# Attention block with binned experts on one core: the expert weights split into 16-bit halves ahead of time

## The chip, the cores and the metric

One NeuronCore of a Trainium2 chip runs the whole kernel. Its engines are TensorE (PE), VectorE (DVE), ScalarE (ACT), GpSimd (POOL) and SyncE (SP), which here only issues DMAs. The metric is the device time of one execution in microseconds; lower is better.

## What is computed

The input is a map of 4096 tokens (64 x 64) with 512 channels. Cut to what matters:

```python
def _L0_ffn_ref(x, W):                       # W: 8 experts of 512 x 512
    mem = jnp.sum(x[..., 0][..., None] > BINS, axis=-1)      # 7 thresholds, 8 bins
    for k in range(8):
        out = out + (memf == k)[:, None] * (xf @ W[k])
...
x = x + _L0_conv_ref(_ln_c(x), w_qkv, rel_height, rel_width) # attention, 4 heads of 128, relative positions
t = _to_tokens(x)
t = t + _L0_ffn_ref(_ln_t(t), L0_ffn_W)
```

Each token goes through one expert only, chosen by its first normalised channel.

## The kernel before

Three functions follow one another, each a block of its own that starts when all engines have left the one before.

**project** (L97). Eight blocks of 512 tokens. A block has 12 outputs (q, k, v of four heads), each of 12 float32r matmuls into one of four PSUM banks, and behind outputs 1 to 4 the products with the relative embeddings (rel). ScalarE writes an output's high 16-bit half, VectorE its low half, SyncE's queue stores both. Between the outputs the next block's x is prepared: VectorE's statistics behind output 3, its normalisation behind output 6 (L413 to L425), TensorE's four turns (L288) behind outputs 7 to 10. There are four buffers for outputs and two for rel products; the next x is loaded at the end of a block. The stage's end waits for all stores (L268 on). The eight blocks are a loop over pairs and two written out.

**attend** (L528). Unrolled; 64 query blocks. TensorE is the busiest engine. Results go to `h1_dram` in 32 stores; SyncE waits for the last one at the end of the stage (`stored`, 16 for each).

**bin_experts** (L957). It routes the tokens and then runs 40 tiles of 128 rows, each with one expert.

Routing: the last statistics, then about 35 small steps of VectorE in order (`route_step`): bins, TensorE's two counting products, prefix sums over tiles (L1226) and over 8 bins (`ends`, L1240), starts (L1245), each token's place. Then `in_tile` (128 x 1280, L1267) and `in_lane` (128 x 4096, L1270) compare the place with all tile and lane numbers. GpSimd multiplies `in_tile` by the token numbers (`number_in_tile`, L1092), and 32 matmuls (L1161) turn the masks into a list of rows for each tile. VectorE copies a tile's list, GpSimd gathers the rows from `h1_dram` by an indirect DMA (L1099) and scatters the results (L1104).

Weights: SyncE loads the eight matrices (1 MB each, 32 bits) into `w_rest`; behind the third it waits for the row statistics and stores them (`norm`, 4096 pieces of 8 bytes, L1077). ScalarE rounds each matrix to `w_hi` (L1185). The remainders (`low_w`, L1052) are made by GpSimd for matrices 0, 1 and 7, by VectorE for 2 and 3 ahead of the slot lists and for 4 to 6 at tile 0.

Tiles: for tile j TensorE turns the rows of tile j + 1 (4 transposes, L1131), reads the tile's expert number into a register, and runs 12 matmuls of 512 columns: low x high, high x low, high x high for 4 channel chunks (L67 to L69). ScalarE copies the turned rows rounded (L1173), VectorE subtracts (L1303). VectorE adds the products to the rows (`res`, L1314) and normalises the rows of tile j + 2 (L1298). Four row buffers: GpSimd gathers tile j + 3 when the result of tile j - 1 is done. TensorE's order in a step is turn of j + 1, then products of j; VectorE's is result of j - 1, remainder of j + 1, rows of j + 2.

Of the kernel before, what the change touches and what calls it, by code (L numbers as in the profile page):

```python
# [50 lines left out]
Q_UP, KV_UP, REL_UP, P_UP, ROW_SHIFT = 8, 5, 14, 15, 21  # L51
MIN_WEIGHT = 2.0 ** -40
# [44 lines left out]
def project(nc, sem, x_t, w_qkv_t, rel_t, ident_in, ident, scales, q_dram, k_dram, v_dram, rel_dram, k_sb, q_sb, lw, lh,  # L97
            k_loaded, q_loaded, bias_loaded):
# [3 lines left out]
    NORM = 2 * TPB + 5 + TPB  # L102

    with ExitStack() as ctx:
# [24 lines left out]
        rel = [sb(f"p_rel{i}", [P, TPB, REL]) for i in range(2)]  # L129
        largest = sb("p_largest", [P, P])  # L130
# [37 lines left out]
        rel_stored = [sem(f"p_rel_stored{i}") for i in range(2)]  # L168

# [13 lines left out]
        with nc.Block() as block:  # L183

            def all_blocks(eng, one):


                with eng.Fori(0, NB // 2 - 1) as m:
                    one(m * 2, 0, True, True)
                    one(m * 2 + 1, 1, True, True)  # L190
                one(NB - 2, 0, True, False)
                one(NB - 1, 1, False, False)

            @block.sync
            def _(sp):
# [56 lines left out]

                def one(tb, p, more, more2):
# [15 lines left out]
                for i in range(2):  # L269
                    sp.wait_ge(rel_stored[i], 16 * (NB * HEADS // 2 + 1))  # L270

# [10 lines left out]
            def _(pe):  # L282
# [31 lines left out]
                def one(tb, p, more, more2):  # L314
                    pe.wait_ge(x_lo_done, (tb + 1) * TPB + 2)
                    for idx in range(OUTS):
# [6 lines left out]
                        product(tb, p, idx)  # L323
                        if 1 <= idx <= HEADS:
# [14 lines left out]
            def _(act):  # L339
# [28 lines left out]

                def one(tb, p, more, more2):
                    for idx in range(OUTS):  # L370
                        high(tb, idx)
                        if 1 <= idx <= HEADS:
# [25 lines left out]
            def _(dve):  # L398
# [39 lines left out]

                def one(tb, p, more, more2):
                    for idx in range(OUTS):  # L440
                        low(tb, idx)
                        if more and idx == HEADS - 1:
# [85 lines left out]
def attend(nc, sem, q_dram, k_dram, v_dram, rel_dram, x_t, h1_dram, stats, first, mv, ident, scales, k_sb, q_sb,  # L528
           lw, lh, k_loaded, q_loaded, bias_loaded):
# [16 lines left out]
    with ExitStack() as ctx:  # L546
# [18 lines left out]
        o_out = sb("a_o_out", [P, TPB, DH])  # L565
# [29 lines left out]
        stored = sem("a_stored")  # L595
# [29 lines left out]
        with nc.Block() as block:  # L625

            @block.sync
            def _(sp):
# [74 lines left out]
                sp.wait_ge(stored, GROUPS * 16)  # L703

# [252 lines left out]
def bin_experts(nc, sem, h1_dram, stats, first, mv, w_bins, steps_in, tri_in, ident, out):  # L957
    RING = 4
    assert TILES % RING == 0
    EARLY = 2  # L960

    with ExitStack() as ctx:
# [3 lines left out]
        w_hi = sb("f_w_hi", [P, BINS, CC, C], F32R)  # L966
        w_rest = sb("f_w_rest", [P, BINS, CC, C])

        widths = [BINS - 1, JT, TILES, P, JT]
        steps = sb("f_steps", [P, sum(widths)])  # L970
        thresholds, full_tiles, tile_numbers, lane_numbers, numbers = [
# [28 lines left out]
        lane_f = sb("f_lane_f", [P, JT])  # L1000
        tile_f = sb("f_tile_f", [P, JT])
        in_lane = sb("f_in_lane", [P, JT, P], F32R)
        in_tile = sb("f_in_tile", [P, JT, TILES])
        number_in_tile = sb("f_number_in_tile", [P, JT, TILES], F32R)
# [8 lines left out]
        xf_hi = [sb(f"f_xfhi{i}", [P, CC, P], F32R) for i in range(2)]  # L1013
        xf_lo = [sb(f"f_xflo{i}", [P, CC, P], F32R) for i in range(2)]

        count_ps = ctx.enter_context(nc.psum_tensor("f_count", [P, 2, BINS * JT], F32))
        slot_ps = ctx.enter_context(nc.psum_tensor("f_slot_ps", [P, TILES], F32))
# [8 lines left out]
        w_hi_done = sem("f_w_hi_done")  # L1026
        w_lo_done = sem("f_w_lo_done")
        last_w_done = sem("f_last_w_done")
# [378 lines left out]
```

## Time and profile before

| | |
|---|---|
| median of 3 runs | 2058.21 us (2058.19 to 2062.74) |
| the profiled execution | 2063.11 us, span 2061.3 us, mean granted clock 0.979 |
| TensorE busy | 1903.4 us (92%) |
| VectorE busy | 1612.0 us (78%) |
| ScalarE busy | 1483.7 us (72%) |
| GpSimd busy | 1091.7 us (53%) |
| project | 0 to 361 us |
| attention | 364 to 1859 us |
| routing | 1862 to 1908 us |
| expert tiles | 1908 to 2051 us |

Line numbers are those of the kernel before. Busy time of TensorE is that of matmuls, which overlap; how fast it works is read from the distance of their starts. `[0.31 <-DVE p_xn L425]` behind a row says that the engine had been idle for 0.31 us and what released it. An SPq row is the issue of a DMA, not its transfer. PEclk is the granted clock of TensorE, 1.00 for 2.4 GHz and 0.50 for 1.2 GHz.

### The profile page before, as it was taken

The numbers are of one execution on the slowest core, as the hardware profiler recorded it, in microseconds if no ns is written. First come the engines' busy times: TensorE is split into PE (matmuls) and PEld (weight loads), VectorE is DVE, ScalarE is ACT, GpSimd is POOL, SyncE is SP. The second block draws the span as 40 slices with busy tenths as digits, with TensorE's granted clock in tenths as the row PEclk, the third lists the DMA queues.
The fourth block names the chain that finished last, engine by engine and source line by source line (L and its number), as shares of the span: only waits on it lengthen the run. The fifth ranks groups of instructions, "written<-read, shape, count | busy, mean of one in ns | idle before, by whom it ended". The sixth has DMA issues, their size and how long they took to land. (4 is left out here: it accounts for less than half of the span.)

```text
span 2061.3 us, 37590 instructions
## 1 busy us (share of the span) xinstructions
PE 1903.4 (92%) x12708; PEld 1353.1 (66%) x12709; DVE 1612.0 (78%) x2737; ACT 1483.7 (72%) x2084; POOL 1091.7 (53%) x675
## 2 busy tenths in 40 slices
PE   4999999799999989999998999999899999981997
PEld 3777777366666655666665566666566666661776
DVE  5443442799999978999998899999889999977664
ACT  3333333698999978989998799999889999973111
POOL 1000000866666655766666566666566666624454
PEclk9999999899999999999999999999999999995999
DMA  4445545899999999999999999999999999996343
GB/s 154 151 137 160 166 148 164 177 181 192 188 187 188 192 213 187 191 182 194 187 187 218 200 184 185 189 189 191 211 211 187 186 187 190 188 169 189 112 144 97
DMA packets 1090341, 368.70 MB, mean 179 GB/s; under 512 B 979070, under 2 KB 1069694, under 8 KB 1090176
## 3 DMA queue, kind: packets, MB, share of 16 engines
q1 hardware_dynamic: 1083776, 347.65, 85.5%
q0 software_dynamic: 6400, 18.92, 2.9%
q8 instruction: 94, 1.54, 0.3%
q14 instruction: 71, 0.58, 0.1%
HBM read 72.84 MB, written 60.85 MB: 65 GB/s over the span
## 5 line engine op out<-in xcount | busy, mean ns | idle before, releaser
L713 POOL TENSOR_TENSOR a_pos<-bias_by_column,bias_by_row 128x1024 f32<-128x1024 f32 x512 | 973.0, 1901 | 812.0 <-DVE a_tops L884 453.0
L900 DVE SCALAR_TENSOR_TENSOR a_r<-a_pair,a_r 128x1024 f16<-128x1024 f32 x512 | 624.5, 1220 | 94.2 <-ACT a_r L842 86.6
L884 DVE CUSTOM_DVE_ANT_0 a_rows<-a_pair,a_pos 128x1024 f32<-128x1024 f32 x512 | 624.9, 1220 | 49.7 <-PE a_pair L69 32.9
L832 ACT ACTIVATE a_pair<-a_rows,a_neg_top,scales 128x1024 f32<-128x1024 f32 x512 | 619.4, 1210 | 46.0 <-DVE a_tops L884 45.6
L842 ACT ACTIVATE a_r<-a_pair 128x1024 f16<-128x1024 f32 x512 | 522.6, 1021 | 49.3 <-issue 23.1
L67 PE MATMUL a_o<-a_p,a_v 128*128 128x256 f16 x1792 | 489.1, 273 | 35.7 <-DMA a_p<-a_r 35.6
L69 PE MATMUL a_o<-a_p,a_v 128*128 128x256 f16 x1792 | 489.3, 273 | 0.0
L68 PE MATMUL a_o<-a_p,a_v 128*128 128x256 f16 x1792 | 489.3, 273 | 0.0
L67 PE MATMUL a_pair<-k,q 128*128 128x512 f16 x1024 | 391.3, 382 | 27.9 <-DVE a_r L900 11.2
L68 PE MATMUL a_pair<-k,q 128*128 128x512 f16 x1024 | 391.1, 382 | 0.0
L69 PE MATMUL a_pair<-k,q 128*128 128x512 f16 x1024 | 390.9, 382 | 0.0
L67 PEld LDWEIGHTS a_o<-a_p,a_v 128*128 128x128 f16 x1792 | 175.4, 98 | 79.6 <-issue 42.6
L436 DVE SCALAR_TENSOR_TENSOR p_out<-p_bank,scales,p_out 128x512 f16<-128x512 f32 x96 | 72.0, 750 | 193.8 <-ACT p_out L359 193.8
L359 ACT ACTIVATE p_out<-p_bank,scales 128x512 f16<-128x512 f32 x96 | 66.0, 688 | 186.9 <-PE p_bank L69 186.9
L68 PEld LDWEIGHTS a_o<-a_p,a_v 128*128 128x128 f16 x1792 | 175.4, 98 | 37.3
L852 ACT ACTIVATE a_p_tail<-a_turn 128x512 f16<-128x512 f16 x256 | 152.0, 594 | 63.5 <-PE a_turn L787 52.4
L69 PEld LDWEIGHTS a_o<-a_p,a_v 128*128 128x128 f16 x1792 | 175.6, 98 | 20.6
L69 PEld LDWEIGHTS a_pair<-k,q 128*128 128x128 f16 x1024 | 100.8, 98 | 122.8 <-issue 3.5
L67 PEld LDWEIGHTS a_pair<-k,q 128*128 128x128 f16 x1024 | 100.6, 98 | 106.1 <-issue 16.1
L68 PEld LDWEIGHTS a_pair<-k,q 128*128 128x128 f16 x1024 | 100.8, 98 | 67.8 <-issue 1.9
L787 PEld LDWEIGHTS a_turn<-a_ident_half,a_r 128*128 128x128 f16 x1024 | 79.1, 98 | 64.2 <-DVE a_r L900 3.8
L1173 ACT ACTIVATE f_xfhi<-f_turn 128x512 fp32r<-128x512 f32 x40 | 24.0, 599 | 124.1 <-PE f_turn L1131 124.1
(154 smaller groups left out, 2371.3 us busy)
## 6 DMA issues: line engine op xcount, KB each, us to landing
rel_products<-p_rel SPq DMA_DIRECT2D x32, 512.0 KB, 3.1
p_x<-x_t SPq DMA_DIRECT2D x8, 1024.0 KB, 5.8
q_halves<-p_out SPq DMA_DIRECT2D x32, 256.0 KB, 2.6
k_halves<-p_out SPq DMA_DIRECT2D x32, 256.0 KB, 2.6
v_halves<-p_out SPq DMA_DIRECT2D x32, 256.0 KB, 2.3
q<-q_halves SPq DMA_DIRECT2D x32, 256.0 KB, 3.9
k<-k_halves SPq DMA_DIRECT2D x16, 512.0 KB, 5.1
a_v<-v_halves SPq DMA_DIRECT2D x16, 512.0 KB, 5.0
```

The source lines that it names most:

```text
L67: pe.matmul(out, w_lo, m_hi, start=first, stop=False)
L68: pe.matmul(out, w_hi, m_lo, start=False, stop=False)
L69: return pe.matmul(out, w_hi, m_hi, start=False, stop=last)
L359: act.activation(half_of(idx, 0), whole_of(idx), ACT.Copy, scale=scale_of(idx)).then_inc(hi_done, 1)
L436: dve.scalar_tensor_tensor(out=half_of(idx, 1), in0=whole_of(idx), scalar=scale_of(idx), in1=half_of(idx, 0), op0=ALU.mult, op1=ALU.subtra ...
L713: pool.tensor_tensor(pos[c][:, :].rearrange("p (x y) -> p x y", y=SIDE), lw[own][:, k, :].unsqueeze(1).to_broadcast([P, CH // SIDE, SIDE]) ...
L787: mm = pe.transpose(tail_ps[:, k * P:(k + 1) * P], r_both[c + i][:, BY_DMA, half, :], ident_half[:, :])
L832: act.activation(weights_of(like, s)[:, :], rows[s][:, :], ACT.Exp, bias=neg_top[:, t:t + 1], scale=scales[:, TRUE_LOGITS:TRUE_LOGITS + 1] ...
L842: act.activation(r_both[c][:, :, 0, :], weights_of(like, s)[:, :].rearrange("p (j k) -> p j k", k=P), ACT.Copy, scale=2.0 ** P_UP).then_in ...
L852: act.activation(p_tail[like % 2][:, c:c + 2, :, own].rearrange("p c s q -> p (c s) q"), tail_ps[:, :].rearrange("p (x q) -> p x q", q=P), ...
L884: dve.tensor_tensor_reduce(rows[s][:, :], score_of(like, s)[:, :], pos[c][:, :], 1.0, -3.0e38, ALU.add, ALU.max, tops[:, t, c:c + 1]) \
L900: dve.scalar_tensor_tensor(out=r_both[c][:, :, 1, :], in0=weights_of(like, s)[:, :].rearrange("p (j k) -> p j k", k=P), scalar=2.0 ** P_UP ...
```

## The change

The eight expert matrices are read in project instead, and written to DRAM as two 16-bit halves each, scaled by a power of two made from the largest weight. The tiles multiply 16-bit halves. GpSimd does no arithmetic in routing.

- project: SyncE loads each matrix twice, at the start of a block: in blocks 0, 1, 2 (two, three, three matrices) for VectorE's maximum behind outputs 4, 5 and 11; in blocks 4 to 7 (two in each) for the halves: ScalarE's high half behind outputs 3 and 5, VectorE's low half behind outputs 4 and 6, the stores behind outputs 7 and 11. The scale is made in block 3 with two transposes. The block loop is written out. The stage's end waits for these stores too.
- attend: `stored` is no longer waited for at the end; GpSimd waits for it (as `h1_stored`) before the first gather. `o_out` moves to the outer scope for that.
- bin_experts: SyncE stores the row statistics first, then loads the halves (8 MB in rows of 8 KB). `low_w` and ScalarE's rounding go. The masks are 16-bit; `in_lane` is made in two parts, and the slot products start with the first. The row number is split into two 16-bit numbers, so slot products have 80 columns instead of 40, one half made by VectorE, one by ScalarE. `res` and `xf_lo` become scalar_tensor_tensor with a scale.

```diff
@@ project, the block loop and SyncE @@
-                with eng.Fori(0, NB // 2 - 1) as m:
-                    one(m * 2, 0, True, True)
-                    one(m * 2 + 1, 1, True, True)
-                one(NB - 2, 0, True, False)
-                one(NB - 1, 1, False, False)
+                for tb in range(NB):
+                    one(tb, tb % 2, tb < NB - 1, tb < NB - 2)
...
+    SEEN_IN = {0: [0, 1], 1: [2, 3, 4], 2: [5, 6, 7]}
+    SCALED_IN = 3
+    SPLIT_IN = {4: [0, 1], 5: [2, 3], 6: [4, 5], 7: [6, 7]}
+    SEE_AT, HIGH_AT, LOW_AT, STORE_AT = [4, 5, 11], [3, 5], [4, 6], [7, 11]
...
+                    sp.dma_start(w_raw[i][:, :, :], w_bins[unit % BINS].rearrange("(c p) n -> p c n", p=P)) \
+                      .then_inc(bin_loaded[i], 16)
...
+                    for k in SEEN_IN.get(tb, []):
+                        load_bin(k)
+                    for k in SPLIT_IN.get(tb, []):
+                        load_bin(BINS + k)
                     for idx in range(OUTS):
                         store_out(tb, idx)
+                        for k, at in zip(SPLIT_IN.get(tb, []), STORE_AT):
+                            if idx == at:
+                                store_bin(k)
@@ project, VectorE @@
                     for idx in range(OUTS):
                         low(tb, idx)
+                        for k, at in zip(SEEN_IN.get(tb, []), SEE_AT):
+                            if idx == at:
+                                see_bin(k)
+                        for k, at in zip(SPLIT_IN.get(tb, []), LOW_AT):
+                            if idx == at:
+                                low_bin(k)
...
                         if more and idx == HEADS + 2:
                             normalise(tb + 1, 1 - p)
@@ attend, SyncE @@
-                sp.wait_ge(stored, GROUPS * 16)
@@ bin_experts @@
+                sp.wait_ge(route_step, NORMED)
+                sp.dma_start(h1_dram[:, C:].rearrange("(t p) c -> p t c", p=P), norm[:, :, :]).then_inc(norm_stored, 16)
                 for k in range(BINS):
...
+                    sp.dma_start(w[:, k, :, :, :].rearrange("p c s n -> p (c s n)"), w_dram[k]).then_inc(w_loaded[k], 16)
+                for k in range(BINS):
+                    sp.wait_ge(w_loaded[k], 16)
+                    sp.sem_inc(w_ready, 1)
...
-                for k in range(EARLY):
-                    low_w(pool, k, w_lo_done)
-
-                pool.wait_ge(route_step, PLACED + 1)
-                pool.tensor_tensor(number_in_tile[:, :, :], in_tile[:, :, :],
-                                   numbers.unsqueeze(2).to_broadcast([P, JT, TILES]), ALU.mult).then_inc(numbered, 1)
+                pool.wait_ge(h1_stored, 16 * GROUPS)
...
+                dve.tensor_tensor(number_in_tile[:, :, 0, :], in_tile[:, :, :],
+                                  rows_up_half[:, :].unsqueeze(2).to_broadcast([P, JT, TILES]), ALU.mult).then_inc(numbered, 1)
+                for i in range(PARTS):
+                    own = slice(i * (JT // PARTS), (i + 1) * (JT // PARTS))
+                    dve.tensor_tensor(in_lane[:, own, :], lane_f[:, own].unsqueeze(2).to_broadcast([P, JT // PARTS, P]),
+                                      lane_numbers_half[:, :].unsqueeze(1).to_broadcast([P, JT // PARTS, P]), ALU.is_equal) \
+                       .then_inc(lanes_done, 1)
```

## Rows read from the trace of the kernel before

**Rows 1.** Timeline, attention's end, routing's start: start us, us, engine, line, operation.

```profile
1858.25 0.49 DVE L931 BATCH_NORM_STATS2 h_stats<-a_o_out 128x6 f32<-128x128 f32 x2
...
1861.92 0.35 SPq L1069 DMA_DIRECT2D f_steps<-steps  x1
```

**Rows 2.** Timeline, routing: the held steps, the masks, and the slot products.

```profile
1870.84 4.79 DVE L1240 TENSOR_TENSOR f_ends<-f_ends 128x8 f32<-128x8 f32 x3
1871.10 8.96 POOL L1052 TENSOR_TENSOR f_w_rest<-f_w_rest,f_w_hi 128x2048 fp32r<-128x2048 f32 x2 [8.38 <-ACT f_w_hi L1185]
...
1875.67 4.43 DVE L1245 TENSOR_SCALAR f_starts<-f_ends 128x8 f32<-128x8 f32 x1
...
1884.22 4.42 DVE L1270 TENSOR_TENSOR f_in_lane<-f_lane_f,f_steps 128x4096 fp32r<-128x4096 f32 x1
...
1890.98 6.99 PE L1161 MATMUL f_slot_ps<-f_number_in_tile,f_in_lane 128*128 128x40 f32 x32 [23.85 <-POOL f_number_in_tile L1092]
```

**Rows 3.** By stretch: us, engines' busy us, PEclk, DMA share, GB/s.

```profile
1874.00:1876.00 2.00, 0.00 (x0) 0.00 (x0) 1.97 (x2) 1.24 (x1) 2.00 (x2) 0.50 1.14 13
...
1884.00:1888.00 4.00, 0.00 (x0) 0.00 (x0) 4.00 (x2) 2.63 (x2) 3.62 (x1) 0.50 1.05 403
```

**Rows 4.** Timeline: first gather, normalisations and product, tile 5's turn.

```profile
1899.40 1.17 POOL L1099 DMA_INDIRECT f_h<-h,f_from  x1 [8.57 <-DVE f_from L1292]
...
1903.13 5.22 DVE L1298 TENSOR_SCALAR f_xf<-f_h 128x512 f32<-128x512 f32 x2 [4.51 <-DMA f_h<-h,f_from]
...
1910.74 0.79 PE L67 MATMUL f_bank<-f_w_hi,f_xflo 128*128 x1 [0.76 <-DVE f_xflo L1303]
...
1911.72 6.68 DVE L1052 TENSOR_TENSOR f_w_rest<-f_w_rest,f_w_hi 128x2048 fp32r<-128x2048 f32 x3
...
1928.04 0.60 PE L1131 MATMUL f_turn<-identity,f_xf 128*128 128x128 f32 x4
```

**Rows 5.** Timeline: one round of the tiles' loop, and tile 39's turn.

```profile
1958.83 0.49 PE L67 MATMUL f_bank<-f_w_hi,f_xflo 128*128 x1
...
1961.72 0.60 PE L1131 MATMUL f_turn<-identity,f_xf 128*128 128x128 f32 x4
1962.03 0.69 DVE L1314 TENSOR_TENSOR f_res<-f_bank,f_h 128x512 f32<-128x512 f32 x1 [0.81 <-PE f_bank L69]
...
1963.67 0.97 POOL L1099 DMA_INDIRECT f_h<-h,f_from  x1 [1.04 <-DVE f_res L1314]
...
1967.62 0.63 DVE L1298 TENSOR_SCALAR f_xf<-f_h 128x512 f32<-128x512 f32 x1 [0.50 <-DMA f_h<-h,f_from]
...
1969.44 0.50 PE L67 MATMUL f_bank<-f_w_hi,f_xflo 128*128 x1 [0.46 <-DVE f_res L1314]
...
2044.11 0.60 PE L1131 MATMUL f_turn<-identity,f_xf 128*128 128x128 f32 x4
```

**Rows 6.** Timeline, TensorE in attention: two 16-bit products, nine between them.

```profile
369.10 0.38 PE L67 MATMUL a_pair<-k,q 128*128 128x512 f16 x1
...
371.25 0.38 PE L68 MATMUL a_pair<-k,q 128*128 128x512 f16 x1
```

**Rows 7.** Timeline, TensorE in project: the next block's first turn.

```profile
142.94 0.65 PE L288 MATMUL p_turn<-identity,p_xn 128*128 128x128 f32 x4 [0.31 <-DVE p_xn L425]
```

**Rows 8.** Timeline, project's block 2: queue and ScalarE; then the page's issues.

```profile
117.45 0.39 SPq L206 DMA_DIRECT2D p_x<-x_t  x1
...
123.38 0.40 SPq L237 DMA_DIRECT2D rel_products<-p_rel  x1
...
130.24 1.12 ACT L365 ACTIVATE p_rel<-p_relps,scales 128x1024 f32<-128x1024 f32 x1 [0.72 <-PE p_relps L69]
...
p_x<-x_t SPq DMA_DIRECT2D x8, 1024.0 KB, 5.8
```

**Rows 9.** Timeline: the end of project and attention's first instruction.

```profile
360.08 0.75 DVE L436 SCALAR_TENSOR_TENSOR p_out<-p_bank,scales,p_out 128x512 f16<-128x512 f32 x1 [2.05 <-ACT p_out L359]
...
364.00 11.19 POOL L713 TENSOR_TENSOR a_pos<-bias_by_column,bias_by_row 128x1024 f32<-128x1024 f32 x6 [333.61 <-SPq L630]
```

More of the change, by code:

```diff
@@ L129, in project @@
         rel = [sb(f"p_rel{i}", [P, TPB, REL]) for i in range(2)]
+        w_seen_by = sb("p_w_seen_by", [P, BINS])
+        w_out = [sb(f"p_w_out{i}", [P, CC, 2, C], F16) for i in range(2)]
+        w_power = sb("p_w_power", [P, 1])
+        w_inverse = sb("p_w_inverse", [P, 1])
         largest = sb("p_largest", [P, P])
@@ L168, in project @@
         rel_stored = [sem(f"p_rel_stored{i}") for i in range(2)]
+        bin_loaded = [sem(f"p_bin_loaded{i}") for i in range(BUFS)]
+        bin_seen = sem("p_bin_seen")
+        bin_hi_done = sem("p_bin_hi_done")
+        bin_lo_done = sem("p_bin_lo_done")
+        bin_stored = [sem(f"p_bin_stored{i}") for i in range(2)]
+        w_largest_done = sem("p_w_largest_done")
+        w_scale_step = sem("p_w_scale_step")
+        w_scale_done = sem("p_w_scale_done")
         def half_of(idx, s):
@@ L954, in _, with bin_experts @@
                 all_blocks(dve, one)
-def bin_experts(nc, sem, h1_dram, stats, first, mv, w_bins, steps_in, tri_in, ident, out):
+def bin_experts(nc, sem, h1_dram, h1_stored, stats, first, mv, w_dram, w_scale, steps_in, tri_in, ident, out):
     RING = 4
     assert TILES % RING == 0
-    EARLY = 2
+    GROUPS = HEADS * NB
+    PARTS = 2
     with ExitStack() as ctx:
@@ L1182, in _ @@
                 act.activation(tri[:, :], tri_raw[:, :], ACT.Copy).then_inc(tri_done, 1)
-                for k in range(BINS):
-                    act.wait_ge(w_loaded[k], 16)
-                    act.activation(w_hi[:, k, :, :], w_rest[:, k, :, :], ACT.Copy).then_inc(w_hi_done, 1)
+                for half, whole in ((lane_numbers_half, lane_numbers), (tile_numbers_half, tile_numbers), (rows_up_half, rows_up)):
+                    act.activation(half[:, :], whole, ACT.Copy).then_inc(halved, 1)
+                act.wait_ge(route_step, PLACED + 1)
+                act.activation(number_in_tile[:, :, 1, :], in_tile[:, :, :], ACT.Copy, scale=row_in).then_inc(numbered, 1)
                 all_tiles(act, high)
@@ L1324, in one @@
                         normalise(j + 2, (i + 2) % RING)
-                    if not before and j == 0:
-                        for k in range(EARLY + 2, BINS - 1):
-                            low_w(dve, k, w_lo_done)
-                        dve.wait_ge(last_w_done, 1)
-                        dve.sem_inc(w_lo_done, 1)
-                dve.wait_ge(slots_done, 2)
+                dve.wait_ge(slots_done, 3)
                 for j in range(RING - 1):
@@ L1373, in metaformer_block @@
             ahead = (k_sb, q_sb, lw, lh, k_loaded, q_loaded, bias_loaded)
-            project(nc, sem, x_t, w_qkv_t, rel_t, ident_in, ident, scales, q_dram, k_dram, v_dram, rel_dram, *ahead)
-            attend(nc, sem, q_dram, k_dram, v_dram, rel_dram, x_t, h1_dram, stats, first, mv, ident, scales, *ahead)
-        bin_experts(nc, sem, h1_dram, stats, first, mv, w_bins, steps, tri, ident, out)
+            project(nc, sem, x_t, w_qkv_t, rel_t, ident_in, ident, scales, q_dram, k_dram, v_dram, rel_dram,
+                    w_bins, w_dram, w_scale, *ahead)
+            attend(nc, sem, q_dram, k_dram, v_dram, rel_dram, x_t, h1_dram, stats, first, mv, ident, scales,
+                   o_out, h1_stored, *ahead)
+        bin_experts(nc, sem, h1_dram, h1_stored, stats, first, mv, w_dram, w_scale, steps, tri, ident, out)
 def kernel(x, L0_conv_w_qkv, L0_conv_rel_height, L0_conv_rel_width, L0_ffn_W):
@@ L1389 @@
     steps = np.tile(np.concatenate([THRESHOLDS, np.arange(JT) * P, np.arange(TILES), np.arange(P)]), (P, 1))
[L1390 removed]
+    steps = np.concatenate([steps, np.tile(np.arange(JT) - JT, (P, 1)), np.arange(P)[:, None]], axis=1).astype(np.float32)
     arrays = {
```

174 lines of the change are left out of this document (122 added, 52 removed).

## The prediction

> **What bounds the kernel now.** Four stretches matter, and the timeline tells them apart. Project (to 361 us) and attention (to 1858 us) keep TensorE over 98% busy except at their ends, so in project whatever holds TensorE up is lost time, and attention is left alone by the change. Routing (1862 to 1908 us) runs on VectorE in small steps. Two of these, on 8 columns each, take over 4 us, both ending as GpSimd's two subtractions end [rows 2]; then TensorE waits for GpSimd's product [rows 2]. The expert tiles (1910 to 2051 us) look bound by TensorE. They are not quite. From the turn of tile 5 [rows 4] to that of tile 39 [rows 5] the mean step is (2044.11 - 1928.04) / 34 = 3.41 us, and 12 products with 4 transposes need about 3.23. [Rows 5] show why: a tile's first product starts at 1958.83, its result leaves VectorE at 1962.03 to 1962.72, the gather that this frees starts at 1963.67, the gathered rows are normalised at 1967.62, and only 1.19 us after that ends do the products of the tile three steps on start, at 1969.44. This loop took 10.6 us, with a late gather; with the commoner delay of 3.5 us from gather to normalisation it is 10.0, or 3.35 a step. Gathers that take 4 us give the rest.
>
> **Part by part.** Gains first, in order of time.
>
> *End of attention.* VectorE ends at 1858.74, routing starts at 1861.92 [rows 1]: the block waited for its last store, 3.4 us. That wait now stands ahead of GpSimd's gathers, 20 us later, where it costs nothing. With 0.4 us for the barrier routing starts at 1859.1: -2.8.
>
> *Routing without GpSimd.* Unheld, the held one of the three prefix steps and the start step take 0.17 and 0.16 us: 4.79 + 4.43 becomes 0.55 + 0.2, or -8.4 [rows 2]. From the start of the lane mask (1884.22) to the end of the slot products (1890.98 + 6.99) there are now 13.75 us. Afterwards: VectorE's number product, 1280 elements at the mask's rate (4.42 us for 4096) and 0.1, is 1.5; the halves of the mask are 2.3 each; the last 16 products follow. At the halved clock [rows 3] 16-bit products of 80 columns are bounded by 0.07 us (80 columns at 1.2 GHz) and the 0.22 us of today's [rows 2]; I take 0.11, twice the spacing of attention's 16-bit transposes, and 0.2 for the last to drain: 2.0. ScalarE's half of the numbers (1.3 us) lies beside the mask. Sum 8.1, so -5.6. The slot arithmetic has a third dependent step, +0.3. The first gather moves by -2.8 - 8.4 - 5.6 + 0.3 = -16.5, from 1899.40 to 1882.9.
>
> The normalisation that follows took 5.22 us for two [rows 4], as GpSimd's last subtraction runs beside it; unheld it is 1.1. Then the pair waits for the second gather, 1.3 us behind the first, so I book -3.6 rather than -4.1; and as the first rows can be turned and copied while the second are awaited, the 2.4 us from the pair's end (1908.35) to the first product become 1.4, -1.0. Against this stands the order of SyncE's queue. The statistics' store (4096 pieces of 8 bytes) now goes first and the 8 MB of halves follow. The store is the stretch in which the DMA moves 13 GB/s, some 8 us; the weights run at 403 GB/s [rows 3], 21 us. So 1862 + 8 + 21 = 1892: the first three gathers, at 1883 to 1886, share the engines with them. Between nothing and the 5 us of three more gathers' worth I take +1.5. First product: 1910.74 - 16.5 - 3.6 - 1.0 + 1.5 = 1891.1, -19.6.
>
> *First tiles.* Before, three subtractions (6.68 us) stand in VectorE's queue at tile 0 [rows 4], and the turn of tile 5, 0.35 us ahead of tile 4's products, comes at 1928.04 [rows 4]: 17.65 us from the first product to those of tile 4. Without them TensorE needs 5.2 (clock still halved) + 3 x 3.04 = 14.3; the gather loop makes it 15.2. So -2.4.
>
> *Tiles in the steady state.* 16-bit products of 512 columns start every 0.215 us (ten steps from 369.10 to 371.25 [rows 6]); the present ones take 2.89 us for twelve [rows 5], about 0.233 each. Twelve save 0.22 us, so TensorE would need 3.02. But the loop sets the pace: 10.0 - 0.22 + 0.06 (VectorE's result with a scale, by the nearest forms 0.75 for 0.69) = 9.85 over three tiles. A recurrence in which a product starts at the later of its predecessor + TensorE's time and the third before + loop, fed with this trace's gather delays, gives 3.42 for before, as measured, and 3.36 after. 34 x 0.055 = -1.9, and -0.4 in the last two tiles.
>
> The Trainium skill (VectorE: DVE Perf Modes, the perf-mode tier table) gives 16-bit tensor_tensor twice the rate, which would halve the three mask steps; the Trainium skill (Vector Engine (DVE) Microarchitecture Reference, 5.1) has one element repeated as a source of such an operation run at the single rate, and these masks repeat one.
>
> *Project pays.* (a) A low half (2048 elements at the lane mask's rate and 0.1: 2.3 us) is put behind output 6, ahead of the next block's normalisation. TensorE already waits 0.31 us for that normalisation at its first turn [rows 7]: no slack. Blocks 4, 5 and 6 lose 2.3 each: +6.9. The low half at output 4 and both of ScalarE's high halves (1.9 us) fit in gaps. (b) The maximum at output 5 runs 0.2 us into output 6 in blocks 0 to 2: +0.6. (c) Blocks 1 and 2 open with 1 MB of x and three matrices: 4 MB at 403 GB/s are 10.8 us, from 117.5 on [rows 8]. The store of the first rel product is issued at 123.38 behind it; with the two outputs and itself it lands near 133, and ScalarE wants that buffer at 130.24 [rows 8]. Behind ScalarE's copy TensorE's next product has about 1.7 us of slack: +1.1 each, +2.2. Blocks 4 to 6 have 3 MB and just fit. (d) Two transposes on TensorE, +0.4. (e) The last matrix is stored last, 1 MB behind the last output. From the last VectorE step (360.83) to attention's first instruction (364.00) it is 3.2 us [rows 9], the last store and the barrier; 1 MB more is 2.7 and its issue 0.3: +3.0. Unrolling the block loop: TensorE shows no gap at the loop's turn, 0. Sum +13.1.
>
> Net: -19.6 - 2.4 - 1.9 - 0.4 + 13.1 = -11.2. The profiled execution (2063.11 us, span 2061.3) would become 2051.9; it is 4.9 above the median of the runs, 2058.21, from which I take the same 11.2: 2047.0.
>
> **Rivals.** *TensorE sets the tiles' pace* (gathers quicker than I read them): 3.02 a tile, 34 x 0.34 = 11.6 more, 2035.4. For it: steps of 3.22 occur. Against: the mean of 3.41 and the loop.
>
> *The masks run at twice the rate*, two 16-bit elements in the time of one of 32: 0.7 + 0.7 + 2.1 less, 2043.5. The mask of today takes 1.08 ns an element [rows 2], and no row has one of 16 bits. It is the Trainium skill's tier table against the Trainium skill's own note on repeated elements, above.
>
> *The first gathers starve behind the weights.* Three gathers late by 6 us, not 1.5, and two or three tiles in the loop held likewise: +5, 2052. For it: by the estimate above all three lie in the weights' stream. By the Trainium skill (DMA: Bandwidth & Descriptors, Queues, rings and completion order) each engine takes its queues in turn, packet by packet, which would keep this small.
>
> *The backlog in project* ends on the other side. If a megabyte costs 3.8 us and not 2.7 (x's load lands after 5.8 [rows 8], of which I take 2 as fixed), the queue at the start of blocks 1 and 2 is 15 us, that of 4 to 6 is 11.4: the first rel buffer comes free 4.4 us later in two blocks and 3 us later in three, 18 more, and the last store 1: 2066. It decides from 2.2 us more a block on, or about 3.3 us a megabyte. Against it: the weight loads of today at 403 GB/s.
>
> *The edit doesn't free the routing*: something else held the 8-column steps. The ends of the rows fit GpSimd's to 0.1 us, so 0.02.
>
> **How the numbers follow.** Forecast 0.53 (its own range 2043 to 2052), TensorE's pace 0.10, double-rate masks 0.08, starved gathers 0.13, backlog 0.14, no release 0.02. About 0.3% (6.2 us) can be told from no change: faster means under 2052.0. Faster: 0.53 + 0.10 + 0.08 less 0.03 from the forecast's edge = 0.68. Same: 0.03 + 0.13 + 0.02 and a third of the backlog = 0.22. Slower: 0.10. The range must take in TensorE's pace and most of the starved gathers; with the backlog left out it is 2035 to 2057.
>
> **What would show it.** Right: the prefix steps at 0.17 us each, routing's start to the first gather 13.7 us shorter than the 37.5 of before; turns of the tiles 3.3 to 3.4 apart with TensorE idle before products; a wait of about 2.6 us before the first turn in blocks 4 to 6; routing about 10 us later at its start (+13.1 - 2.8). Wrong: a tile step of 3.0; waits of ScalarE for rel stores in every block; mask halves of 1.2 us; gathers over 5 us. Least sure are (c), (e) and the gathers beside the weights.

## The result, and the profile after

The changed kernel takes 2068.03 us (median of 6 runs, 2065.64 to 2074.47) against 2060.30 for the kernel before on the same chip (6 runs): ratio 1.0041, 95% interval 1.0029 to 1.0053. It is slower by 0.4%, where 2047.0 was predicted and 2057 was the upper end. The profiled execution took 2074.47 us, span 2072.7 us, 11.4 more than the span of before. By stretch, each from the start of one to the start of the next:

| | before | after | measured | predicted |
|---|---|---|---|---|
| project, to attention's first instruction | 364.00 | 391.13 | +27.1 | +13.1 |
| attention | 1494.7 | 1500.3 | +5.6 | 0 |
| end of attention to routing | 3.18 | 0.27 | -2.9 | -2.8 |
| routing to first gather | 37.48 | 23.03 | -14.4 | -13.7 |
| first gather to first product | 11.34 | 11.52 | +0.2 | -3.1 |
| first product to tile 5's turn | 17.30 | 14.96 | -2.3 | -2.4 |
| tiles 5 to 39 | 116.1 | 114.3 | -1.7 | -1.9 |
| the rest | 17.2 | 17.1 | -0.1 | -0.4 |

From attention's end on the change brings 21.3 us. Project takes more than that back. Its blocks, read from the first turn of one block to that of the next (41.1 us each before), now take 45.75, 45.39, 40.99, 43.40, 47.06 and 47.70 us, and the rest 60.6 instead of 56.7. Timeline of the changed kernel, project (start us, us, engine, line, operation), blocks 1, 4, 5 and the end; the SPq rows are issues, and the brackets give idle time and releaser:

```profile
75.42 0.44 SPq L221 DMA_DIRECT2D p_x<-x_t  x1
75.92 1.91 SPq L280 DMA_DIRECT2D p_w_raw<-w_bins  x3
...
92.98 1.11 ACT L417 ACTIVATE p_rel<-p_relps,scales 128x1024 f32<-128x1024 f32 x1 [5.08 <-DMA rel_products<-p_rel]
...
94.24 0.27 PE L68 MATMUL p_relps<-p_rel_hi,p_out 128*128 128x256 f16 x1 [2.96 <-ACT p_rel L417]
...
235.75 0.66 PE L331 MATMUL p_turn<-identity,p_xn 128*128 128x128 f32 x4 [2.48 <-DVE p_xn L489]
...
250.91 0.50 SPq L285 DMA_DIRECT2D w_halves<-p_w_out  x1
251.52 1.99 SPq L221 DMA_DIRECT2D p_x<-x_t  x1
253.56 1.31 SPq L280 DMA_DIRECT2D p_w_raw<-w_bins  x2
...
267.58 1.11 ACT L417 ACTIVATE p_rel<-p_relps,scales 128x1024 f32<-128x1024 f32 x1 [2.24 <-DMA rel_products<-p_rel]
...
268.84 0.27 PE L68 MATMUL p_relps<-p_rel_hi,p_out 128*128 128x256 f16 x1 [2.01 <-ACT p_rel L417]
...
386.09 0.50 SPq L285 DMA_DIRECT2D w_halves<-p_w_out  x1
```

Two kinds of stop are seen. TensorE waits 2.96 us in block 1 because ScalarE waited 5.08 us for a buffer whose store stands in the queue behind x and three matrices [rows 8]. And it waits 2.48 us before the turn of block 4 [rows 7]. Block 5 has the first kind as well, and the rows say why: a store of 1 MB goes out 0.6 us ahead of x. The same project by stretch (us; busy us of TensorE's matmuls, of its weight loads, of VectorE, ScalarE and GpSimd; PEclk, DMA share, GB/s):

```profile
81.00:84.00 3.00, 3.00 (x20) 2.31 (x19) 0.19 (x1) 1.11 (x2) 0.00 (x0) 1.00 1.04 395
...
93.00:96.00 3.00, 1.76 (x13) 1.50 (x14) 1.29 (x2) 1.67 (x2) 0.00 (x0) 0.85 0.74 254
96.00:99.00 3.00, 3.00 (x10) 2.36 (x10) 1.65 (x1) 1.11 (x1) 0.00 (x0) 0.58 0.65 226
...
269.00:272.00 3.00, 3.00 (x15) 2.25 (x14) 2.69 (x2) 0.96 (x2) 0.00 (x0) 0.53 0.90 320
```

TensorE is busy again from 94.24 on, but the granted clock is 0.58 from 96 to 99 and 0.53 from 269 to 272. The stop of 2.96 us thus made block 1 longer by 4.63. It falls five times so: behind the rel stops of blocks 1, 2 and 5 and behind the turns' stops of blocks 5 and 6; not behind block 4's turn, nor behind block 6's rel stop. All rel stops together, from the waits of the changed kernel (engine, line, releaser: total us, times, longest):

```profile
ACT p_rel L417 <- DMA rel_products<-p_rel: 15.1, 4, 5.1
PE p_relps L68 <- ACT p_rel L417: 10.3, 4, 3.0
```

Routing and the first tiles, timeline of the changed kernel; answers to [rows 1], [rows 2], [rows 4] and [rows 5]:

```profile
1891.73 0.35 SPq L1173 DMA_DIRECT2D f_steps<-steps  x1
...
1900.65 0.57 DVE L1340 TENSOR_TENSOR f_ends<-f_ends 128x8 f32<-128x8 f32 x3
1901.25 0.17 DVE L1345 TENSOR_SCALAR f_starts<-f_ends 128x8 f32<-128x8 f32 x1
...
1905.66 1.49 DVE L1372 TENSOR_TENSOR f_number_in_tile<-f_in_tile,f_rows_up 128x1280 f16<-128x1280 f16 x1
1907.07 4.49 DVE L1376 TENSOR_TENSOR f_in_lane<-f_lane_f,f_lane_numbers 128x2048 f16<-128x2048 f16 x2
...
1911.61 1.25 PE L1259 MATMUL f_slot_ps<-f_number_in_tile,f_in_lane 128*128 128x80 f16 x16 [0.89 <-DVE f_in_lane L1376]
...
1914.76 1.14 POOL L1197 DMA_INDIRECT f_h<-h,f_from  x1 [22.23 <-DVE f_from L1398]
...
1922.78 0.55 DVE L1404 TENSOR_SCALAR f_xf<-f_h 128x512 f32<-128x512 f32 x1 [8.93 <-DMA f_h<-h,f_from]
...
1926.28 0.60 PE L68 MATMUL f_bank<-f_w,f_xflo 128*128 x1
...
1941.24 0.60 PE L1228 MATMUL f_turn<-identity,f_xf 128*128 128x128 f32 x4
...
2055.58 0.60 PE L1228 MATMUL f_turn<-identity,f_xf 128*128 128x128 f32 x4
```

The held steps are free: 0.57 for three. But the first rows are normalised 8.0 us after their gather starts, where it was 3.7 [rows 4]. By stretch (columns as above) the DMA was then still full of weights, and those had started late, behind the statistics' store:

```profile
1896.00:1898.00 2.00, 0.76 (x2) 0.50 (x2) 0.98 (x4) 0.00 (x0) 0.00 (x0) 0.50 0.75 14
...
1904.00:1908.00 4.00, 0.00 (x0) 0.00 (x0) 3.93 (x5) 1.36 (x1) 0.00 (x0) 0.50 1.03 418
...
1916.00:1920.00 4.00, 0.00 (x0) 0.00 (x0) 0.00 (x0) 0.00 (x0) 1.89 (x2) 0.50 1.01 421
```

### The profile page after: what moved, and what is told of

Its sections match the earlier page's. It is cut to its first block and busy times, and to the rows that moved or that the text cites. A ratio compares the mean times of both kernels' runs of the same rounds, so it can differ in the third digit from the quotient of the medians.

```text
span 2072.7 us, 36966 instructions
## 1 busy us (share of the span) xinstructions
PE 1900.5 (92%) x12710; PEld 1313.2 (63%) x12711; DVE 1629.0 (79%) x2759; ACT 1484.2 (72%) x2088; POOL 1072.9 (52%) x671
## 5 line engine op out<-in xcount | busy, mean ns | idle before, releaser
L68 PEld LDWEIGHTS a_pair<-k,q 128*128 128x128 f16 x1024 | 100.5, 98 | 105.7 <-issue 12.3
L69 PEld LDWEIGHTS a_pair<-k,q 128*128 128x128 f16 x1024 | 100.6, 98 | 67.5 <-issue 1.4
L1272 ACT ACTIVATE f_xfhi<-f_turn 128x512 f16<-128x512 f32 x40 | 23.9, 597 | 125.9 <-PE f_turn L1228 125.9
## 6 DMA issues: line engine op xcount, KB each, us to landing
p_w_raw<-w_bins SPq DMA_DIRECT2D x16, 1024.0 KB, 10.1
```

What stands on the lines that cost most here:

```text
L68: pe.matmul(out, w_lo, m_hi, start=first, stop=False)
L69: pe.matmul(out, w_hi, m_lo, start=False, stop=False)
```

## The experiments

Each was compared with the kernel before on its own chip (2059.3 to 2062.0 us there); the changed kernel stands at 2068.0.

**e1: the weight traffic spread over the blocks.**

```diff
-    SEE_AT, HIGH_AT, LOW_AT, STORE_AT = [4, 5, 11], [3, 5], [4, 6], [7, 11]
+    SEE_AT, HIGH_AT, LOW_AT, STORE_AT = [4, 5, 11], [3, 5], [4, 6], [5, 8]
+    LOAD_AT = {(0, 5): [2], (0, 7): [3], (0, 9): [4], (1, 6): [5], (1, 8): [6], (2, 5): [7]}
+    for tb, pair in SPLIT_IN.items():
+        LOAD_AT[(tb - 1, 6)], LOAD_AT[(tb - 1, 10)] = [BINS + pair[0]], [BINS + pair[1]]
...
-                    for k in SEEN_IN.get(tb, []):
-                        load_bin(k)
-                    for k in SPLIT_IN.get(tb, []):
-                        load_bin(BINS + k)
+                    if tb == 0:
+                        load_bin(0)
+                        load_bin(1)
                     for idx in range(OUTS):
                         store_out(tb, idx)
...
+                        for unit in LOAD_AT.get((tb, idx), []):
+                            load_bin(unit)
```

> The changed kernel with its weight traffic moved only: a matrix is loaded behind outputs 6 and 10 of the block before it is needed (5, 7, 9 or 6, 8 for the maxima) and stored behind outputs 5 and 8, so that x's load meets none of it. Theory (the opening of blocks 1, 2, 5 and 6 queues 4 MB, x, three matrices or two and the last store of the block before, ahead of the first rel store; ScalarE waits for that store, TensorE for ScalarE, and the clock falls to 0.5 for 3 us behind the stop): ScalarE's 15.1 us of waits for rel stores vanish; blocks 1 and 2 fall from 45.6 to about 41.3 us, 5 and 6 from 47.4 to about 43.5 to 45 (the stop before the turn stays); project ends near 377, about 14 to 16 earlier; with the last store now behind output 8 another 3 off: total 2050 to 2053. Rival (the stops come from the engines' work on the matrices, their shared queue slots and not from the DMA): project still ends near 390, 2066 to 2068.

2053.85 us (12 runs), ratio 0.9966 (0.9951 to 0.9981). ScalarE has no wait for a rel store left; blocks 1 and 2 take 41.05 and 41.08 us, project ends at 374.5, 16.6 us sooner. The theory holds. From the turn of block 3 to that of 6 it is 43.40, 44.68 and 43.30, the stops before the turns being still there. The one that is 1.3 longer begins with a turn of 1.12 us instead of 0.66: the clock fell behind that stop.

**e2: the low halves earlier.** `HIGH_AT, LOW_AT = [3, 4], [4, 5]` instead of `[3, 5], [4, 6]`.

> The changed kernel with ScalarE's high halves behind outputs 3 and 4 and VectorE's low halves behind 4 and 5 instead of 3, 5 and 4, 6; the DMAs stay. Theory (the low half ahead of the normalisation holds the turn): the wait of 2.5 us before the turn in blocks 4, 5 and 6 falls to 0.5 or less, and the clock's fall behind it goes too: 2 + 3.6 + 3.6, about -8, 2060. Rival (the clock falls because of the rel stop ahead, not of this wait): -6, 2062, with the clock at 0.5 still seen behind the rel stop. Rival (the low half at output 5 pushes the normalisation as far): no change, 2068.

2062.41 us (12 runs), ratio 1.0008 (0.9995 to 1.0020), project ends at 381.3, 9.9 us sooner. The waits before the turns fall from 2.48 to 0.35. From the turn of block 3 to that of 6 it is 41.26, 43.34 and 45.40 us, 2.1, 3.7 and 2.3 less. The rel stops are still there (10.1 us in four). Behind block 5's the clock stays at 1.00, behind block 6's it is 0.50 from 310 to 313: the reverse of after. So the first rival is right in part, and a stop of this size makes the clock fall in some cases and not in others.

**e3: no weight work in project at all.**

```diff
-    SEEN_IN = {0: [0, 1], 1: [2, 3, 4], 2: [5, 6, 7]}
-    SCALED_IN = 3
-    SPLIT_IN = {4: [0, 1], 5: [2, 3], 6: [4, 5], 7: [6, 7]}
+    SEEN_IN = {}
+    SCALED_IN = -9
+    SPLIT_IN = {}
```

> The changed kernel without any of the weight work in project: no loads, maxima, halves, scale or stores (the tiles multiply other 16-bit numbers of the same shape and size, from the stored q halves, so the output is meaningless). Theory (project carries the whole cost of the change, 27 us in the profile, and attention's 5.6 us are its spread from run to run): project ends at 364, 2060.3 - 21 = 2039 to 2041. Rival (the tensor moved to the outer scope, or the code's new length, slows attention too): project 364, but attention 1500 us where the kernel before has 1495, 2045.

2042.48 us (6 runs), ratio 0.9914 (0.9892 to 0.9935), project ends at 364.4. So project's price is 25.6 us in the medians, and it is the DMA and engine work, not the loop written out.

**e8: only the block's second store earlier.** `STORE_AT = [7, 9]` instead of `[7, 11]`.

> The changed kernel with the second store of a block behind output 9 instead of 11; nothing else. Theory (blocks 5 and 6 stop at their rel store because the 1 MB store of the block before is queued just ahead of x's load and the two matrices, so that 4 MB and not 3 open the block): with it gone ScalarE's waits for rel stores in blocks 5 and 6 vanish or fall under 1 us, the clock's fall behind them too, blocks 1 and 2 keep theirs; blocks 5 and 6 fall from 47.4 to 43.4 to 45, and project's end loses the last store's 3 us: about -8, 2060. Rival (three matrices' worth, x and two loads, is enough for a stop): blocks 5 and 6 stay above 46, only the end gains, 2065.

2061.76 us (12 runs), ratio 1.0011 (1.0001 to 1.0022), project ends at 384.8: 6.3 of the 8 expected. Blocks 1 and 2 stay at 45.6 and 45.3, the steps to the turns of 5 and 6 fall to 44.7 and 45.3 (2.3 and 2.4 less), and their waits for rel stores (230 to 335 us) shrink to one of 0.9:

```profile
ACT p_rel L417 <- DMA rel_products<-p_rel: 0.9, 1, 0.9
```

So 3 MB do just fit, but for 0.6 us; it was the fourth that the prediction had not counted. The gain is less than the 8 us expected in part because the clock now fell behind the turn of block 4 too (0.50 from 235.6 to 239.1), where it had not in the changed kernel.

**e5: both mends of project.** e1's traffic, with `HIGH_AT, LOW_AT = [1, 3], [2, 4]`.

> The spread traffic of e1 and besides ScalarE's high halves behind outputs 1 and 3, VectorE's low halves behind outputs 2 and 4, where the rel products leave it 3.3 us idle in each output. Theory (all of project's cost is the two kinds of stop, the clock behind them, and the last store): every block 41.0 to 41.4 us, project ends at 364 to 365.5, as without any weight work (364.4 there); total 2042 to 2045, faster than both kernels. Rival (the 32 MB... that the split moves and the engines' extra work cost something in themselves): project stays above 368, 2047 or more.

2044.28 us (6 runs), ratio 0.9922 (0.9906 to 0.9938): faster than both kernels. Blocks take 41.0 to 41.1 us and project ends at 363.7, 27.4 us sooner, though all 24 MB still move. The work costs nothing; its place cost 27 us.

**e4: the last four matrices behind the third gather.**

```diff
                 for k in range(BINS):
+                    if k == 4:
+                        sp.wait_ge(gathered[2], 16)
```

> The changed kernel with the last four matrices issued only when the third gather has landed. Theory (the first gather takes 8.0 us because it shares the DMA engines with the last of the 8 MB): it takes 3.4 to 4.5, the first product comes 3.5 to 4 earlier, 2064. Rival (the first gather is slow for itself, a cold start of GpSimd's queue): it still takes 8, no change. A new wait is possible: a tile of expert 4 or later that comes before its matrix, but these lie behind tile 15 or so, 20 us after the load ends.

2071.04 us (6 runs), ratio 1.0048 (1.0029 to 1.0066), no better than the changed kernel (1.0041). The first rows are normalised after 3.7 us instead of 8.0, so the weights do hold the first gather up. But only 2.3 us reach the first product, as SyncE tells TensorE of the first matrices behind its new wait, and 1.2 of these are gone at tile 5:

```profile
1923.11 0.61 PE L68 MATMUL f_bank<-f_w,f_xflo 128*128 x1 [2.35 <-SPq L1183]
```

**e6: e5, the four matrices one by one.** Each is loaded when the gather of tile 2, 3, 4 or 5 has landed.

> e5, and in the tiles the first four matrices are loaded before the gathers, each of the other four only when the gather of tile 2, 3, 4 or 5 has landed; unlike e4 the first four are told ready without waiting for these. Theory (in e4 the first gather came 3.9 us sooner, but the first product waited for a signal behind the third gather, and gathers 3 and 4 met 4 MB at once): first gather 4.5 us or less, first product 3 to 4 us sooner than in e5, the lead kept to tile 5: 2038 to 2042. Rival (the clock of the first tiles comes back by TensorE's activity alone and the gather loop eats the lead): first product sooner, the turn of tile 5 not, same as e5.

2046.04 us (6 runs), ratio 0.9925 (0.9905 to 0.9945), no better than e5. The first product comes 7.1 us after the gather instead of 11.5, and by tile 5 the lead over e5 is under 1; a later gather comes late each time a matrix is under way. In this timeline row of e6 the normalisation waits 1.97 us for a gather, in a stretch (columns as before) in which TensorE stops and its clock falls again:

```profile
1905.83 0.60 DVE L1420 TENSOR_SCALAR f_xf<-f_h 128x512 f32<-128x512 f32 x1 [1.97 <-DMA f_h<-h,f_from]
```

```profile
1905.00:1908.00 3.00, 1.14 (x7) 0.71 (x7) 1.56 (x5) 0.60 (x1) 1.02 (x1) 1.00 0.78 216
1908.00:1911.00 3.00, 3.00 (x9) 1.06 (x8) 1.07 (x4) 0.00 (x0) 2.00 (x2) 0.52 0.96 370
```

**e7: the kernel before with attention's edits alone.** `stored` is waited for ahead of the first gather, `o_out` is in the outer scope.

> The kernel before with the edits of attention alone: the output buffer in the outer scope, the last store no longer waited for at attention's end but ahead of the first gather. Theory (the wait is worth 2.9 us and attention itself is untouched; its 1500 us against 1495 is spread): routing starts 0.3 us after attention's last step instead of 3.2, 2061.5 - 2.9 = 2058.6, a ratio of 0.9986. Rival (the moved buffer slows attention by the 2 to 5 us that the changed kernels' profiles show): attention's stage 1498 to 1500 us, the total unchanged or up to 2 us above before.

2059.36 us (12 runs), ratio 0.9998 (0.9988 to 1.0009). Routing starts 2.9 us sooner, but the first gather only 1.7: the steps that wait for GpSimd take the rest. Timeline of e7, against 4.79 in [rows 2]:

```profile
1871.99 8.57 DVE L1238 TENSOR_TENSOR f_ends<-f_ends 128x8 f32<-128x8 f32 x3
```

The step is worth its 2.9 only together with the routing edit.

**e9 and e18: is attention longer by the change?** The kernel before once more, and with project's loop written out (`for tb in range(NB)`).

> The kernel before, unchanged, for a second profile of its attention. Theory (attention is slower in the changed kernels by some 4 us): 1492 to 1495 us between its first and last step, as in the first profile (1494.7). Rival (spread from run to run): 1497 to 1500, as in the changed kernels' profiles (1496.9 to 1500.8).

> The kernel before with project's block loop written out, nothing else. The prediction booked 0 for that edit. Theory (0): turns 41.1 us apart, project ends at 364 to 365, attention 1492 to 1495, ratio 1.000. Rival (the longer code is what makes attention of the changed kernels 2 to 5 us longer where the buffers are not on a multiple of 512): attention 1497 to 1500, total about 2064, ratio 1.002.

e9: attention 1494.9 us (a single run, 2062.47 us). e18: 2063.24 us (12 runs), ratio 1.0007 (0.9994 to 1.0019), attention 1497.5, blocks 41.0. The written-out loop costs nothing, as predicted.

**e10 to e17: where attention's buffers lie.** The new buffer `w_scale` (2 columns) is declared ahead of attention's buffers, so it and `o_out` move them. The kernels here differ from before, from after or from e5 in an unused or wider buffer at that place only. There are two exceptions: e16 has 32 bytes more between the source `a_r` and the destination `a_p` of the transposing DMAs, and e15 has e5's buffers and another order of two DRAM tensors. e10:

```diff
-        w_scale = ctx.enter_context(nc.sbuf_tensor("w_scale", [P, 2], F32))
+        w_scale = ctx.enter_context(nc.sbuf_tensor("w_scale", [P, 16], F32))
```

> e5 with the scale's buffer 16 columns wide instead of 2. It lies ahead of all of attention's buffers; with 2 columns (32 bytes after rounding) they start at byte addresses 32 past a multiple of 64, in the kernel before and in e7 on a multiple of 64, and so they do here. Theory (that shift makes attention's tens of thousands of small DMA pieces slower; the DMA is at 100 to 107% of its engines there): attention 1493 to 1495 us instead of 1500.1, total 2038 to 2040. Rival (spread, or the place of the tensors in DRAM): attention 1497 to 1501, total 2044 as e5.

> The kernel before with an unused buffer of 2 columns ahead of attention's buffers, which moves them by 32 bytes, and nothing else. Theory (the shift costs attention 4 to 5 us): 2060 + 4.5 = 2064.5, ratio 1.002. Rival (no such effect): ratio 1.000.

> The changed kernel with the scale's buffer 16 columns wide. Theory (shift): attention 1494 to 1496 us, total 2068.0 - 4.5 = 2063.5. Rival (no effect): 2068.

> The kernel before with an unused buffer of 16 columns (64 bytes) ahead of attention's buffers, so that the score buffers a_r start at 115200, a multiple of 512, and not at 115136, and the transposed ones a_p at 131584. Theory (the 30 us that e12 gained over the changed kernel are the place of these buffers in SBUF, whatever the kernel): the transposing DMAs land after 3.8 us instead of 4.6, attention 1464 us, total about 2030, below e12 with the change (2037.1), so that the change still costs what project costs. Rival (the gain needs the change's other buffers): 2060.

> e10 with 128 bytes more ahead of attention's buffers: a_r starts at 117376, a multiple of 128 but not of 256. Theory (multiples of 128 are enough): attention 1464, 2009. Rival (256 or 512 is needed): attention about 1500, 2044; or something between, if it goes by degrees.

> e5 with the tensor of the halves behind h1 in DRAM instead of ahead of it, so that h1 lies where it does in the kernel before. Theory (the 4 to 5 us by which attention is slower in the changed kernels are h1's place): attention 1495, total 2039.5. Rival (not that): attention 1500, 2044.

> e10 with a gap of 32 bytes between a_r, the source of the transposing DMAs, and a_p, their destination: only the destination and what lies behind it are off. Theory (the destination's place decides): attention back to 1495 to 1500, about 2043. Rival (the source's place decides): 1464, 2009. Both count: between.

> e10 with 256 bytes more ahead of attention's buffers: a_r starts at 117504, a multiple of 256 but not of 512. Theory (the transposing DMA reads its source in pieces that must not cross a multiple of 256 bytes): attention 1464, DMAs landing after 3.8 us, total 2009. Rival (512 is needed): attention 1497, 2042. By the Trainium skill (DMA: Bandwidth & Descriptors, How a descriptor splits into AXI transactions) a read that does not start at a multiple of 256 bytes is fetched from the multiple below, which is the theory's side.

| kernel | a_r starts at | past a multiple of 256 | attention us | total us | ratio to before |
|---|---|---|---|---|---|
| before | 115136 | 192 | 1494.7 | 2060.3 | 1 |
| e11, before | 115168 | 224 | 1492.1 | 2060.80 | 1.0008 (0.9996 to 1.0019) |
| after | 117216 | 224 | 1500.3 | 2068.03 | 1.0041 (1.0029 to 1.0053) |
| e15, e5 with DRAM order | 117216 | 224 | 1497.5 | 2042.84 | 0.9919 (0.9902 to 0.9937) |
| e14, e5 moved | 117376 | 128 | 1496.9 | 2041.23 | 0.9904 (0.9881 to 0.9927) |
| e17, e5 moved | 117504 | 0 (256 past 512) | 1463.1 | 2011.14 | 0.9759 (0.9741 to 0.9778) |
| e10, e5 moved | 117248 | 0 | 1464.0 | 2009.19 | 0.9756 (0.9740 to 0.9772) |
| e16, e10 with a_p off by 32 | 117248 | 0 | 1463.7 | 2009.86 | 0.9759 (0.9739 to 0.9779) |
| e12, after | 117248 | 0 | 1464.4 | 2037.14 | 0.9889 (0.9874 to 0.9905) |
| e13, before | 115200 | 0 | 1462.9 | 2030.98 | 0.9862 (0.9844 to 0.9881) |

The theory that 32 bytes cost 4 us was wrong twice: e11 shows nothing, and e10 and e12 gained 35 and 31 us where 4 to 6 were expected. What decides is whether the source of the transposing DMAs starts at a multiple of 256 bytes. That it is the source is shown in part only: the buffers of k, q and v lie ahead of `a_r` and reach a multiple of 256 together with it in all five kernels with the shorter attention, and no run moved them apart. e16 rules out what lies behind `a_r`, and of the DMAs in attention it is the transposing ones that land clearly sooner, and the 32 stores of h a little (4.4 us in e12, 4.8 in after); the loads of q, k and v do not (3.7, 5.1 and 5.4 us in e12, 3.8, 5.0 and 4.7 in after). The issues' view (what, queue, count, median us to landing) of after and of e10:

```profile
a_p<-a_r SPq DMA_TRANSPOSE x512, 4.6
```

```profile
a_p<-a_r SPq DMA_TRANSPOSE x512, 3.8
```

and the waits (total us, times, longest) of attention, after and e10 (the partners that differ in nothing else, e12 and e5, have 13.5 and 39.1 us):

```profile
PE a_o L68 <- DMA a_p<-a_r: 40.7, 30, 3.4
```

```profile
PE a_o L68 <- DMA a_p<-a_r: 14.0, 15, 2.5
```

By stretch, attention of before, of after and of e10 as one line each (the last three columns are PEclk, DMA share and GB/s):

```profile
364.00:1858.00 1494.00, 1426.82 (x10368) 973.40 (x10368) 1334.74 (x2202) 1314.54 (x1858) 981.21 (x575) 0.99 1.05 191
```

```profile
391.00:1891.00 1500.00, 1427.32 (x10368) 974.63 (x10368) 1336.28 (x2203) 1314.44 (x1858) 981.16 (x576) 0.99 1.04 190
```

```profile
365.00:1829.00 1464.00, 1420.63 (x10368) 974.09 (x10368) 1334.54 (x2204) 1316.94 (x1858) 981.99 (x576) 0.99 0.98 195
```

The DMA is full in all three. Each stretch less the busy time of TensorE's matmuls is 67.2, 72.7 and 43.4 us, so most of the gain is idle time of TensorE. Most of the rest is clock: the stretches at the halved clock, counted at half their length, come to 12.5 us in attention of after and to 19.2 in e5, but to 6.1 in e12 and 8.2 in e10.

e12 shows one thing more. Its project is that of the changed kernel, ends at the same 391 us and has the same rel stops (10.2 us in four), but blocks 1 and 2 take 43.74 and 43.45 us and not 45.75 and 45.39. The same stretch behind block 1's stop, in after and in e12:

```profile
95.00:98.00 3.00, 3.00 (x12) 2.40 (x10) 2.65 (x2) 1.11 (x1) 0.00 (x0) 0.51 0.75 256
```

```profile
95.00:98.00 3.00, 3.00 (x18) 2.50 (x16) 2.60 (x2) 1.12 (x1) 0.00 (x0) 1.00 0.80 277
```

Without the clock's fall the block pays for the stop of 2.50 us alone. e12 pays elsewhere: its clock is at 0.57 from 314 to 322, at block 6's rel stop, behind which it stayed at 1.00 in after. So behind which stop the clock falls is not fixed by the kernel.

e10 is the best version, 2.4% below the kernel before. With the buffers on a multiple of 256 the change by itself is still slower: e12 against e13, 0.9889 against 0.9862 of before, is some 5.6 us, and the mended e10 is faster than e13 by 22 us.

## Why the prediction failed, point by point

*Rightly read.* The end of attention (-2.8, measured -2.9). The held steps and the masks: first gather 14.4 us sooner where the same steps (-8.4, -5.6, +0.3) gave 13.7. The masks run at one element per 1.10 to 1.16 ns in 16 bits (1.49 us for 1280, 4.49 for 4096), no faster than the 1.08 in 32 bits [rows 2]. The doubled rate of the Trainium skill (VectorE: DVE Perf Modes, the perf-mode tier table) does not appear, and its note (Vector Engine (DVE) Microarchitecture Reference, 5.1) on a repeated element holds. The first tiles (-2.4, measured -2.3) and the loop (3.36 us a step forecast, 3.363 measured, the loop and not TensorE as the bound) are right. So are (a) by itself, 2.28 us in block 4 for 2.3; (e), the last store, 2.6 us in e2 (59.3 against 56.7 behind the last turn, with no stop at that turn) for 3.0; and the written-out loop at 0. (b) and (d) cost nothing where 0.6 and 0.4 were booked.

*Mis-sized: the first gathers.* "Between nothing and the 5 us of three more gathers' worth I take +1.5". The first rows came 4.3 us later after their gather than before, so that the 3.1 us booked behind the gather (-3.6 - 1.0 + 1.5) came out as +0.2: the gains of 4.6 were nearly right (from the first normalisation to the first product it is 3.5 us instead of 7.6, -4.1), and the +1.5 was +4.3. This is the rival of the starved gathers, in its first half. e4 shows the cause by taking the weights away (3.7 us), and e4 and e6 show nothing to win by moving the loads: both end no better than their bases (2071.04 us against 2068.03, 2046.04 against 2044.28), as something later waits for a matrix or behind one. The rule that each engine takes its queues in turn (the Trainium skill, DMA: Bandwidth & Descriptors, Queues, rings and completion order) would have kept it small; these gathers took 4.3 us more.

*Failed: (c), "Blocks 1 and 2 open with 1 MB of x and three matrices ... +2.2. Blocks 4 to 6 have 3 MB and just fit."* Project's 27.1 us are 10.3 of rel stops, 6.8 of turn stops, 2.6 of the last store and, as what is left over, 7.4 of clock in five falls (block 1: 4.63 - 2.96 = 1.7 for one). Booked were 2.2, 6.9, 3.0, 0, and 1.0 for (b) and (d). The missing 14.0 us are thus two terms (+8.1 and +7.4, less 1.5 that the small ones came out below their booking):
- Rel stops, 10.3 for 2.2. In blocks 5 and 6 a transfer was left out: the second store of the block before is issued behind output 11, just ahead of x, so that 4 MB open the block and not 3, and TensorE stops for 2.0 and 2.7 us. e8 moved that store alone and both stops shrank to 0.6 together. The store was in the diff; the sum had weighed it at the end of the stage only. In blocks 1 and 2 the stop was mis-sized: block 1's rel store landed at 92.98, 17.6 us behind the issue of x at 75.42, where 15.6 was forecast (133 against 117.45); TensorE lost 2.96 us, not 1.1. The rate was nearly as forecast once the queue was full (370 to 401 GB/s from 79.5 to 93), about 2.7 us a megabyte, but from 76.5 to 79.5 it was only 209 to 259. That start, worth some 1.3 us by these rates, stood in no term. So the backlog rival, which named 2066 by 3.8 us a megabyte, came near the right time for a reason that is not this one.
- The clock, 7.4 for 0. No term of the sum priced what a stop costs behind its end, though [rows 3] show the halved clock in routing.

e1, e2 and e8 undid the parts one by one, and e5 left nothing of the 27 us.

*Attention* was left out of the sum as untouched. Its 5.6 us in this profile are not all the change's: five profiles of the kernel before and its variants give 1492.1 to 1497.5, ten of the changed kernels off the multiple of 256 give 1496.7 to 1500.8. The medians differ by 7.7 us, and the other stretches by 5.8, which leaves it 2. What makes these 2 is open: the scale's 32 bytes (e11), the DRAM order (e15) and the written-out loop (e18) do not show it within their intervals. A rival that no run tested is the clock, which falls in attention too. Counted as above its falls there cost 11.0 us in before, 12.5 in after and 19.2 in e5; in the five profiles of before and its variants they cost 12.3 on average, in the ten of changed kernels 16.8, while the stage differs by some 3 us on average. In this pair it is not the clock but idle time of TensorE (72.7 us against 67.2); e5's attention takes the same 1500 us with the idle time of before (67.5).

The recorded working has slips too small to matter: the wait at attention's end is 3.2 us [rows 1] and not 3.4, four matrices of 1024 KB at 403 GB/s take 10.4 us and not 10.8, 2.89 us for twelve products are 0.241 each and not 0.233, and the gather loop of 10.6 us with 3.5 instead of its own 3.95 us of delay comes to 10.15 and not 10.0.

## What to carry to other kernels

In a stage whose busiest engine has no slack, list for each block boundary every transfer that any part of the change puts into the queue there, stores of the block before included, and add the queue's start and the clock's fall to each stop: here 1 MB too much cost a stop of 2.0 to 2.7 us a block, and 1.7 us more where the clock fell behind it, while the same bytes placed between outputs cost nothing. Put an engine's extra work behind the steps at which it waits longest, not behind the one that the next turn hangs on. Look up the start addresses of buffers that a transposing DMA reads: every small buffer declared ahead of them moves them.

## What the hardware showed that was not expected

- The transposing DMAs, 512 with sources of 3584 bytes a partition, land after 3.8 to 3.9 us where the source (and with it the buffers ahead of it) starts at a multiple of 256 bytes and after 4.5 to 4.6 where it starts 128, 192 or 224 past one; where the destination starts does not matter (e16). It is worth 28 to 35 us of 2060, more than the whole change, in the kernel before as well. The Trainium skill (DMA: Bandwidth & Descriptors, How a descriptor splits into AXI transactions) says that a read which does not start at a multiple of 256 bytes is fetched from the multiple below it; the runs agree on where the step lies (e14 at 128, e17 at 256); what it is worth they alone show.
- TensorE's granted clock fell to the lower of its two levels (0.51 to 0.58 over stretches of 3 us) for about 3 us behind single stops of 2 to 3 us in a stage that is otherwise full, which cost 1.7 us each time, and not behind every such stop: not behind block 4's turn in after, block 5's rel stop in e2 or the rel stops of blocks 1 and 2 in e12, whose project is the same as after's.
- With a store of 4096 pieces of 8 bytes issued 0.4 us ahead of 8 MB of loads on the same queue, the DMA moved 14 GB/s at first and reached 418 GB/s only some 8 us later. In before, where that store stands behind three of the matrices, the slow stretch comes later, with 13 GB/s [rows 3]; no run moved the store alone.
